# Two graph layers over a 8192x8192 matrix: inputs laid out on the host, every slice split, one engine for the low parts

## The diff under test

The host lays `adj`, `x` and `h` out so that each partition's part of a chunk is one run of 16 KB with the columns already on the partitions. VectorE no longer turns anything; there are no whole slices and no PSUM detour. ScalarE casts a batch straight from the loaded buffer, VectorE subtracts it in place there. The ring has four buffers, freed when their products are done; partitions 64 to 127 are loaded from ScalarE's queue, each half with one DMA. The residual is added from the split `x` instead of from a load, and the partial sums of the last visits are added by VectorE instead of by a matmul. The output leaves in the same kind of layout and is put back on the host.

```diff
-RING = 3
-SLOTS = 4
-HIGHS = 2
+RING = 4
+HIGHS = 3
...
-BANKS = 5
+BANKS = 6
...
+            def load_adj(q):
+                sp.dma_start(adj_in[0:HALF, q % RING, :, :], adj_of(q)[0:HALF]).then_inc(adj_loaded[q % RING], 16)
...
             for n in range(TOTAL):
-                if n % PER_CHUNK == PER_CHUNK - 1:
-                    q = n // PER_CHUNK + RING
-                    if q < LOADS:
-                        sp.wait_ge(turned_ready, n + 1)
-                        if in_psum(n):
-                            sp.wait_ge(turned_ps_ready, psums[n + 1])
-                        load_adj(sp, (0, 1), q)
...
+                if n % PER_CHUNK == PER_CHUNK - 1 and n // PER_CHUNK + RING < LOADS:
+                    if new_x(n - 2) and new_x(n - 2) + 1 < CHUNKS:
+                        load_x(new_x(n - 2) + 1)
+                    sp.wait_ge(multiplied, n + 1)
+                    load_adj(n // PER_CHUNK + RING)
...
+            def lower(n):
+                q, part = slot(n)
+                dve.wait_ge(high_ready, n + 1)
+                nc.vector.tensor_tensor(low[:, q, part, :], adj_in[:, q, part, :],
+                                        high[n % HIGHS][:, :, :].bitcast(F32), ALU.subtract).then_inc(low_ready, 1)
...
+            def sum_last(f):
+                v = ended[LAST][f]
+                dve.wait_ge(multiplied, end_batch[v])
+                dve.wait_ge(part_loaded[f % PARTS], 16 * (f // PARTS + 1))
...
+                nc.vector.tensor_tensor(last_acc[f % 2][:, :], acc[bank(v)][:, :], part_in[f % PARTS][:, :],
+                                        ALU.add).then_inc(last_summed, 1)
...
+            def load_adj(q):
+                act.dma_start(adj_in[HALF:P, q % RING, :, :], adj_of(q)[HALF:P]).then_inc(adj_loaded[q % RING], 16)
...
             def heighten(n):
...
+                q, part = slot(n)
+                if n < PER_CHUNK:
+                    act.wait_ge(first_loaded[n], 16)
+                elif n % PER_CHUNK == 0:
+                    count = n // PER_CHUNK // RING + (q > 0)
+                    act.wait_ge(adj_loaded[q], 32 * count)
                 if n >= HIGHS:
                     act.wait_ge(highs_used, n - HIGHS + 1)
                     act.wait_ge(low_ready, n - HIGHS + 1)
...
+                nc.scalar.copy(high[n % HIGHS][:, :, :], adj_in[:, q, part, :]).then_inc(high_ready, 1)
...
             for n in range(TOTAL):
                 heighten(n)
-                if n % PER_CHUNK == PER_CHUNK - 1 and n // PER_CHUNK + RING < LOADS:
-                    load_adj(act, (2, 3), n // PER_CHUNK + RING)
+
+                done = n + 1 - HIGHS - PER_CHUNK + 1
+                if done > 0 and done % PER_CHUNK == 0 and done // PER_CHUNK - 1 + RING < LOADS:
+                    act.wait_ge(multiplied, done)
+                    load_adj(done // PER_CHUNK - 1 + RING)
...
                 pe.wait_ge(high_ready, n + 1)
-                s0 = slices(n)[0]
-                for s in range(s0, BATCH):
...
+                for s in range(BATCH):
+                    for to, split, begins_here, _ in targets(n):
                         for u in (1, 0):
...
+                            last = nc.tensor.matmul(to, split[:, k * BATCH + s, u, :], high[n % HIGHS][:, s, :],
+                                                    start=begins_here and s == 0 and u == 1, stop=False)
...
+    laid = {
+        "x": inputs["x"].reshape(n // CHUNK, SLICES, P, f).transpose(0, 2, 1, 3),
+        "adj": inputs["adj"].reshape(n // ROWS, ROWS, n // CHUNK, SLICES, P).transpose(0, 2, 4, 3, 1),
+        "L0_gnn_h": inputs["L0_gnn_h"].reshape(n // ROWS, TILES, P, f).transpose(0, 2, 1, 3),
+    }
```

More of the change, by code:

```diff
@@ L36 @@
 EVACUATE = 2
[L37 to L47, removed]
+ADD_X = 5
+LAST_COLUMN = 5
+ADD_H = 6
+STATS = 7
+NORMALISE = 8
+TURN_BACK = 10
+PART = 11
+BIAS = 12
+SPLIT_Y = 13
+STORE_PART = 12
+LOAD_H = 15
+SPACING = 9
 MID_SUM = 2
@@ L52 @@
 MID_NEXT = 6
-LAST_ROWS = 2
+LAST_SUM = 2
+LAST_ROWS = 3
 LAST_STATS = 5
@@ L87, in plan @@
     light = list(range(1, chunks))
-    steps += [(2, c, False) for c in light] + [(3, c, False) for c in light[:3]] + [(2, 0, True)]
-    steps += [(3, c, False) for c in light[3:]] + [(3, 0, True)]
+    steps += [(2, c, False) for c in light] + [(3, c, False) for c in light[:4]] + [(2, 0, True)]
+    steps += [(3, c, False) for c in light[4:]] + [(3, 0, True)]
     for i in range(2, chunks):
@@ L123, in bass_adj_resnorm @@
 def bass_adj_resnorm(nc, x, adj, h, w, b, out):
[L124 to L128, removed]
+    CHUNKS, _, _, F = x.shape
+    BLOCKS = h.shape[0]
+    assert F == P and adj.shape == (BLOCKS, CHUNKS, P, SLICES, ROWS)
+    HALF = P // 2
     visits, steps = plan(CHUNKS)
@@ L187, in new_x @@
         return c if n % (2 * PER_CHUNK) == 1 and c < CHUNKS else None
[L191 to L215, removed]
     part_d = nc.dram_tensor("part_scratch", (BLOCKS, P, ROWS), F32).ap()
-    xt_v, ht_v, outt_v = tiled(x), tiled(h), tiled(out)
     with ExitStack() as ctx:
@@ L233, in bass_adj_resnorm @@
         YC = CHUNKS - 1
-        y_bytes = YC * SPLITS * 2 * F * 4
-        slot_bytes = BATCH * ROWS * 4
+        y_bytes = YC * SLICES * 2 * F * 4
+        x_bytes = CHUNKS * SLICES * 2 * F * 4
+        ring_bytes = RING * SLICES * ROWS * 4
         at = (nc.sbuf_base + 31) // 32 * 32
[L237 to L240, removed]
+        x_at = at + y_bytes + ring_bytes
+        sb("slab", [P, (y_bytes + ring_bytes + x_bytes) // 4])
+        y_split = nc.alloc_sbuf_tensor_at("y_split", [P, YC * SLICES, 2, F], F32R, offset=at)
         x_raw = nc.alloc_sbuf_tensor_at("x_raw", [P, CHUNKS, SLICES, F], F32, offset=at)
[L243 to L256, removed]
+        adj_in = nc.alloc_sbuf_tensor_at("adj_in", [P, RING, SLICES, ROWS], F32, offset=at + y_bytes)
+        low = nc.alloc_sbuf_tensor_at("low", [P, RING, SLICES, ROWS], F32R, offset=at + y_bytes)
+        x_split = nc.alloc_sbuf_tensor_at("x_split", [P, CHUNKS * SLICES, 2, F], F32R, offset=x_at)
         tiles_at = x_at + x_bytes // CHUNKS
@@ L259, in bass_adj_resnorm @@
                    for t in range(PARTS)]
-        acc_sb1 = nc.alloc_sbuf_tensor_at("acc_sb1", [P, TILES, P], F32, offset=tiles_at + PARTS * ROWS * 4)
+        acc_sb1 = nc.alloc_sbuf_tensor_at("acc_sb1", [P, ROWS], F32, offset=tiles_at + PARTS * ROWS * 4)
         normed1 = nc.alloc_sbuf_tensor_at("normed1", [P, TILES, F], F32, offset=tiles_at + (PARTS + 1) * ROWS * 4)
-        y_full = sb("y_full", [P, YC, F])
-        y_full2 = sb("y_full2", [P, YC - FULL2_Y, F])
+        high = [sb(f"high{t}", [P, BATCH, ROWS], F32R) for t in range(HIGHS)]
         x_sum = sb("x_sum", [P, 2, SLICES])
         x_shift = sb("x_shift", [P, 2, SLICES])
-        acc_sb = sb("acc_sb", [P, TILES, P])
-        resid = sb("resid", [P, TILES, F])
+        acc_sb = sb("acc_sb", [P, ROWS])
         h_in = sb("h_in", [P, TILES, F])
@@ L310, in y_of, with slot @@
         def y_of(c):
[L312 to L316, removed]
-        def x_of(c):
-            return (x_full[:, c, :], x_full2[:, c, :]), x_split[:, c * SPLITS:(c + 1) * SPLITS, :, :]
+            return y_split[:, c * SLICES:(c + 1) * SLICES, :, :] if c < YC else x_of(0)
+        def x_of(c):
+            return x_split[:, c * SLICES:(c + 1) * SLICES, :, :]
+        def slot(n):
+            k = n % PER_CHUNK
+            return n // PER_CHUNK % RING, slice(k * BATCH, (k + 1) * BATCH)
+        first_loaded = [sem(f"first_loaded{k}") for k in range(PER_CHUNK)]
         adj_loaded = [sem(f"adj_loaded{s}") for s in range(RING)]
-        first_loaded = [sem(f"first_loaded{k}") for k in range(PER_CHUNK)]
         x_loaded = [sem(f"x_loaded{c}") for c in range(CHUNKS)]
@@ L352, in bass_adj_resnorm @@
         last_col_ready = sem("last_col_ready")
+        x_high_added = sem("x_high_added")
         x_added = sem("x_added")
@@ L384, in bass_adj_resnorm, with adj_of @@
         out_stored = [sem(f"out_stored{t}") for t in range(2)]
-        out_stored_sp = [sem(f"out_stored_sp{t}") for t in range(2)]
-        def load_adj(eng, quads, q):
+        def adj_of(q):
             v, c, _ = steps[q]
[L389 to L406, removed]
+            return adj[place(v), c]
         block = ctx.enter_context(nc.Block())
@@ L411, in _, with load_first, load_x @@
         def _(sp):
[L412 to L424, removed]
+            def load_adj(q):
+                sp.dma_start(adj_in[0:HALF, q % RING, :, :], adj_of(q)[0:HALF]).then_inc(adj_loaded[q % RING], 16)
+            def load_first(k):
+                part = slice(k * BATCH, (k + 1) * BATCH)
+                sp.dma_start(adj_in[:, 0, part, :], adj_of(0)[:, part, :]).then_inc(first_loaded[k], 16)
+            def load_x(c):
+                sp.dma_start(x_raw[:, c, :, :], x[c]).then_inc(x_loaded[c], 16)
+            load_x(0)
+            load_first(0)
+            load_first(1)
+            load_adj(1)
+            load_x(1)
+            load_adj(2)
+            load_adj(3)
```

(173 more changed lines are left out.)

118 lines of the change are left out of this document (24 added, 94 removed).

## The computation

```python
def L0(x, adj, h):
    return 0.9 * (adj @ x) + 0.1 * h

def L1(values, adj, W, b):
    fc = values @ W + b
    d_inv_sqrt = 1.0 / (jnp.sqrt(jnp.sum(adj, axis=1)) + 1e-8)
    return (adj * d_inv_sqrt[:, None] * d_inv_sqrt[None, :]) @ fc

x = layernorm(x + L0(x, adj, h))
x = layernorm(x + L1(x, adj, W, b))
```

## The kernel as it stood

| what | value |
| --- | --- |
| time, median of 3 runs | 1,590.93 us (1,586.42 to 1,592.96) |
| the profiled execution: its time / its span | 1,589.9 us / 1,588.1 us |
| busy: TensorE / VectorE / ScalarE / GpSimd | 1,535.6 / 1,278.5 / 825.9 / 1,305.9 us |
| moved by DMA | 450.17 MB, mean 283 GB/s |
| DMA packets; of these under 2 KB | 446,270; 440,416 |
| fp32r matmuls L931 / L943 | 3,436 / 1,718 records |
| float32 matmuls of whole slices L921 | 660 records, two to a slice |
| VectorE: turning L468 + L475, subtracting L454 | 744.1 + 233.7, 213.3 us busy |
| ScalarE: casting L618 + L621 | 506.5 + 189.1 us busy |
| GpSimd: subtracting L767 | 1,174.2 us busy |

### Its profile

One profiled execution on the slowest core, in us unless ns is written; L12 is line 12 of the kernel. 1 busy time (PEld: TensorE's weight loads), 2 busy tenths in 40 slices (PEclk: granted clock), 3 DMA queues, 4 the chain that ended last, 5 costly groups with the idle time before them and its releaser, 6 DMA issues.

```text
span 1588.1 us, 18490 instructions
## 1 busy us (share of the span) xinstructions
PE 1535.6 (97%) x6166; PEld 1134.5 (71%) x6166; DVE 1278.5 (81%) x1612; ACT 825.9 (52%) x1308; POOL 1305.9 (82%) x632
## 2 busy tenths in 40 slices
PE   4899899999999999999999999999999999999997
PEld 2566677777777777777777777777777777766564
DVE  4788888788897878777688879787877887888886
ACT  4765555454554444444454446454544544556566
POOL 5999999887887777767678878787876887899997
PEclk9999999999999999999999999999999999999999
DMA  9999999999999999899899999999999999999995
GB/s 283 327 320 309 301 330 313 297 295 299 266 272 282 255 244 257 234 244 229 238 250 301 298 278 286 293 303 263 277 297 257 278 283 269 302 347 347 342 321 152
DMA packets 446270, 450.17 MB, mean 283 GB/s; under 512 B 17248, under 2 KB 440416, under 8 KB 446176
## 3 DMA queue, kind: packets, MB, share of 16 engines
q1 hardware_dynamic: 220352, 213.54, 49.7%
q10 hardware_dynamic: 216608, 211.84, 47.5%
q0 software_dynamic: 9216, 23.61, 4.9%
HBM read 438.44 MB, written 10.49 MB: 283 GB/s over the span
## 4 chain that ended last, share of the span: by engine, by line
PE 74%; DMA 10%; POOL 8%; DVE 3%; ACT 3%; issue 1%; ACTq 1%; DVEq 0%
PE acc L931 40%; PE acc L943 20%; PE acc L921 12%; POOL low L767 6%; DMA adj_in<-in_adj_dram 5%; DMA x_raw<-in_x_dram 4%; DVE turned L468 2%; POOL out_dram L820 1%; ACT x_raw L599 1%; PE nat L978 1%; ACT high L618 1%; ACTq L393 1%; DVE x_sum L447 1%; PE nat L952 0%; PE side L970 0%
## 5 line engine op out<-in xcount | busy, mean ns | idle before, releaser
L767 POOL TENSOR_TENSOR low<-turned,high 128x1024 fp32r<-128x1024 f32 (+1 forms) x400 | 1174.2, 2956 | 253.0 <-ACT high L618 250.0
L468 DVE STREAM_TRANSPOSE turned<-adj_in 128x1536 f32<-128x1536 f32 (+1 forms) x400 | 744.1, 1860 | 214.3 <-PE acc L943 179.5
L618 ACT CAST high<-turned 128x1024 fp32r<-128x1024 f32 (+1 forms) x400 | 506.5, 1266 | 697.9 <-PE acc L931 387.3
L931 PE MATMUL acc<-high,x_split 128*128 128x512 f32 x1900 | 613.4, 437 | 16.1 <-ACT high L618 16.1
L931 PEld LDWEIGHTS acc<-high,x_split 128*128 128x128 f32 x1900 | 360.0, 191 | 184.9 <-issue 79.1
L931 PE MATMUL acc<-high,y_split 128*128 128x512 f32 x1536 | 462.9, 410 | 0.5 <-ACT high L618 0.3
L931 PEld LDWEIGHTS acc<-high,y_split 128*128 128x128 f32 x1536 | 287.7, 188 | 93.3 <-issue 30.4
L943 PE MATMUL acc<-low,x_split 128*128 128x512 f32 x950 | 311.5, 393 | 7.6 <-POOL low L767 7.5
L943 PE MATMUL acc<-low,y_split 128*128 128x512 f32 x768 | 257.4, 391 | 2.5 <-POOL low L767 2.5
L475 DVE STREAM_TRANSPOSE turned_ps<-adj_in 128x512 f32<-128x512 f32 x326 | 233.7, 717 | 8.7
L454 DVE TENSOR_TENSOR low<-turned_ps,high 128x512 fp32r<-128x512 f32 x326 | 213.3, 654 | 20.3 <-ACT high L621 20.3
(11 more groups left out here) (75 smaller groups left out, 496.5 us busy)
## 6 DMA issues: line engine op xcount, KB each, us to landing
adj_in<-in_adj_dram SPq DMA_DIRECT2D x398, 512.0 KB, 8.8
adj_in<-in_adj_dram ACTq DMA_DIRECT2D x398, 512.0 KB, 10.3
part_scratch<-normed POOLq DMA_DIRECT2D x19, 256.0 KB, 6.0
resid<-in_x_dram POOLq DMA_DIRECT2D x64, 64.0 KB, 3.8
h_in<-in_L_gnn_h_dram POOLq DMA_DIRECT2D x64, 64.0 KB, 6.5
part_in<-part_scratch POOLq DMA_DIRECT2D x16, 256.0 KB, 6.8
out_dram<-normed POOLq DMA_DIRECT2D x40, 64.0 KB, 5.7
x_raw<-in_x_dram SPq DMA_DIRECT2D x16, 128.0 KB, 11.2
```

What stands on the lines that cost most here:

```text
L468: nc.vector.transpose(turned[t][:, 0:m, :].rearrange("p s (g r) -> p s g r", r=QUAD), view[:, k * BATCH:k * BATCH + m, :, :]).then_inc(tur ...
L618: nc.scalar.copy(high[n % HIGHS][:, 0:s1 - s0, :], turned[t][:, s0:s1, :]).then_inc(high_ready, 1)
L767: nc.gpsimd.tensor_tensor(low[t][:, s0:s1, :], turned[t][:, s0:s1, :], high[n % HIGHS][:, 0:s1 - s0, :].bitcast(F32), ALU.subtract).then_i ...
L931: last = nc.tensor.matmul(to, split[:, k * BATCH + s - 1, u, :], high[n % HIGHS][:, s - s0, :], start=False, stop=False)
```

## Timing with the edit

New time over old: 1.2376, so slower.

The changed kernel takes 1,969.07 us (median of 4 runs, 1,956.84 to 1,975.37) against 1,589.88 us: 1.2376 times as long, 95% interval 1.2306 to 1.2447. The profiled execution took 1,956.84 us, its span is 1,954.3 us.

The account below looks back on a forecast made before the run. The prediction took TensorE to bound the kernel over most of its span: 1,425 us of its work, 25 for the load, 35 for start and end, 5 for stalls, 1,490 us in sum; 8 times in 10 between 1,450 and 1,540.

Parts of the forecast that it names:

- TensorE's sum: Over the whole kernel: all 2,048 slices split, 6,144 matmuls, 1,389 us; 1,425 us in all, 80 us less than before.
- VectorE's subtraction: Per batch, VectorE subtracts everything: estimated 2.25 to 2.6 us, under TensorE's 2.72 us for a batch of single products.
- ScalarE's cast: Per batch: claimed to stay under the 2.72 us that a batch of single products takes TensorE.
- The load was to run: Single-product stretches: 385 GB/s needed, somewhat over 338 expected; about 60 chunks lose 0.4 us each, 25 us.
- The slower case that the forecast named: Buffers freed only after the last product, one DMA per half: load at 265 GB/s, 1,655 us; slower given 0.07.
- The terms for start and end: Start and end of the kernel: claimed to cost about 35 us on top of TensorE's matmuls and the load.
- small stalls: Short waits, place not given: 5 us added to the forecast time.
- The 80 us that TensorE was to save: TensorE over the whole kernel: 1,425 us instead of 1,505, by splitting all slices and moving partial sums to VectorE.
- the forecast's prices: TensorE's cost per slice: 0.88 us for an unsplit slice, 0.68 us for a split one of three matmuls.

## Review

### Why the prediction was wrong

The forecast was 1,490 us, faster by 6%; measured were 1,969 us, 24% slower. Main cause: the load. The change made two DMAs of each chunk, one for partitions 0 to 63 from SyncE's queue and one for partitions 64 to 127 from ScalarE's, and loaded each partition in one run of 16 KB. With one DMA over all 128 partitions, the same runs at the same addresses, the kernel took 1,665.2 us. So 304 of the 479 us between forecast and measurement are the split by partitions, with runs this long. Two queues are not to blame: splitting the same load by slices, each DMA over 128 partitions in runs of 8 KB, gave 1,670.2 us. Nor are the addresses: with the halves kept and the runs 20 KB apart instead of 16 it took 1,960.2 us.

Point by point:

- TensorE's sum (0.226 us per matmul, so 1,425 us with every slice split) was sound as a price. The matmuls of the changed kernel, at the full clock, are as far apart, 1.82 us for eight. So were VectorE's subtraction, 2.29 us for a batch where 2.25 to 2.6 was estimated, and ScalarE's cast of 1.91 us, under TensorE's 2.72.
- The load was to run, with longer runs per partition, at somewhat more than 338 GB/s and so to cost 25 us: this step failed. The rate fell to 228 GB/s on average with the DMA engines busy all the time, and ScalarE waited 600 us for loads. The forecast took the rate for a matter of run length and did not ask which partitions one DMA reaches. A median 16 KB packet took 1.11 us with halves and 0.61 us with a DMA of 128 partitions.
- The Trainium skill, SBUF — State Buffer, Door 1: The DMA port swizzle, says that partitions 0 to 63 reach only 8 of the 16 ports into the buffers; the Trainium skill, SBUF — State Buffer, "Can I just issue two DMAs to hit both halves?", says that two DMAs on the two halves do not make up for it. With 16 KB runs the outcome here agrees: 228 GB/s with halves, and a 2 MB load over 128 partitions that lands in half the time of a 1 MB half. The kernel before does not: each of its queues also loaded one half, in runs of 1 KB, and it moved up to 347 GB/s. So the halves cost here together with longer runs; why the run's length matters stays open. That the ports are the mechanism is the page's account; no run here shows a port.
- The slower case that the forecast named, a load at 265 GB/s and 1,655 us, had the right place and too small a size: it put the blame on the late freeing of buffers and on one DMA per half where there were two. With a single DMA per chunk, freed as late, the 304 us were gone.
- The terms for start and end, 35 us, and for small stalls, 5 us, were the second step that failed: with the load cured, 175 us were still left over the forecast. GpSimd had been a third engine between load and TensorE. Now ScalarE casts and VectorE subtracts for every batch, three batches ahead at most, and both also do the finish of each block, in order. When one waits long for the other there, the feed stops and TensorE runs dry: in the last 240 us of the kernel with the single load it waited 55.8 us for cast batches, and between 1,440 and 1,600 us its granted clock was 0.89. Taking the mutual waits out of the last layer's finish, with instructions of the same sizes on other data, saved 82 us (to 1,583.2); that kernel leaves out the true normalisation and so prices the waits only. Loading x one part earlier saved 43 us (to 1,621.8). Both together would be 1,540 us by sum, an estimate; where the last 50 us lie was not tried. The same kind of waits in the first layer's finish (70.9 us of ScalarE on VectorE's bias alone, in the kernel with the single load) are a candidate only.
- The 80 us that TensorE was to save lie, by the forecast's prices, for about 42 us in batches 80 to 360 of the 400, where 210 of the 330 unsplit slices were, and for about 22 us in the last 40 batches (40 unsplit slices and nearly all partial sums). In the former the kernel with the single load gains 21 us over the one before. In the latter it loses 53 us, since the feed stalls, and with the mutual waits out it gains 26.

### What to carry to other kernels

Give every large load in long runs all 128 partitions; if two queues must share it, split along the free dimension. When a change takes an engine out of a chain, look not at the busy time of the ones that remain but at what else they do in order: a hand-over that was hidden behind a third engine's buffer now stops the feed. A matmul saved in a stretch that the feed limits is worth nothing until the feed can follow.

### What the runs showed of the hardware

With one queue on each half of the partitions the kernel moved 228 GB/s on average in runs of 16 KB and 250 GB/s in runs of 2 KB, with the DMA engines shown as busy nearly all the time; in runs of 1 KB, the kernel before, it was 283 on average and up to 347 in a slice of the page. A full DMA share is no sign of a full rate: the changed kernel had a share of 1.01 at 242 GB/s between 1,300 and 1,600 us, the kernel with the single load and without the mutual waits 0.89 at 362 GB/s from 1,440 us to its end. There, with DMAs over all partitions, a slice of the page reached 421 GB/s. Spacing the 16 KB runs 20 KB apart changed nothing (1,960.2 us). The Trainium skill, DMA: Bandwidth & Descriptors, Latency and other measured facts, reports copies that get slower as the distance between partitions' rows grows from 512 KB to 4 MB; at 16 KB this case shows no such loss.

The granted clock fell where TensorE had gaps: it was 0.74 on average between 40 and 120 us of the full change, where TensorE was busy for 40 of 80 us, and 1.00 between 700 and 1,000 us, where it was busy for 293 of 300 us. In the first of these stretches the trace's clock records alternate between the full clock, 2.4 GHz, and half of it, 1.2 GHz. Behind a gap of 8 us eight high matmuls start within 3.58 us there (46.40 to 49.98), and soon after within 1.81 again:

```profile
46.40 3.78 PE L781 MATMUL acc<-high,x_split 128*128 128x512 f32 x8 [8.00 <-ACT high L549]
49.98 1.42 PE L790 MATMUL acc<-low,x_split 128*128 128x512 f32 x4
...
53.98 1.98 PE L781 MATMUL acc<-high,x_split 128*128 128x512 f32 x8
55.79 1.07 PE L790 MATMUL acc<-low,x_split 128*128 128x512 f32 x4
```

A stalled feed so costs TensorE the gap and then slower matmuls. How much of the kernel's time the second part makes was not measured by a run.
